# Attention sums issued as two adjacent eighths every four key scores

## The diff under test

Each tuple lists the steps for the pieces in order: key tile 0 first and second half, key tile 1 first and second half, and so on. The two halves of a key tile now share a step in both tuples.

```diff
-        PV_SLOTS = ((11, 12, 13, 15, 17, 19, 21, 23), (9, 11, 13, 15, 17, 19, 21, 23))
+        PV_SLOTS = ((12, 12, 15, 15, 19, 19, 23, 23), (11, 11, 15, 15, 19, 19, 23, 23))
```

## The program it belongs to

```python
q, k, v = (heads(xn @ W.T + b) for W, b in (Wq, Wk, Wv))      # 16 heads of 8
attn = softmax(einsum('bqhd,bkhd->bhqk', q, k) / sqrt(8)) * head_mask
x = x + einsum('bhqk,bkhd->bqhd', attn, v) @ Wo.T + bo
y = layernorm(x)
x = x + shared_ffn(y) + sum(gate[e] * ffn[e](y) for e in top2(softmax(y @ Wr)))
```

## The kernel as it stood

| what | before |
|---|---|
| median of 3 runs | 599.21 us (597.47 to 600.32) |
| the profiled execution's own time | 595.94 us |
| its span | 594.1 us |
| PE busy | 580.9 us, 98% |
| DVE busy | 496.3 us, 84% |
| ACT busy | 451.5 us, 76% |
| PE busy from 150 to 230 us | 78.79 of 80.00 us |
| DVE, ACT busy in that stretch | 74.91, 70.89 us |
| granted TensorE clock | 1.000 of full speed |

### Profiler output for the unedited kernel

One profiled execution on the slowest core, in us unless ns is written; L12 is line 12 of the kernel. 1 busy time (PEld: TensorE's weight loads), 2 busy tenths in 40 slices (PEclk: granted clock), 3 DMA queues, 4 the chain that ended last, 5 costly groups with the idle time before them and its releaser, 6 DMA issues.

```text
span 594.1 us, 20539 instructions
## 1 busy us (share of the span) xinstructions
PE 580.9 (98%) x7494; PEld 338.3 (57%) x7494; DVE 496.3 (84%) x1076; ACT 451.5 (76%) x961; POOL 280.5 (47%) x479
## 2 busy tenths in 40 slices
PE   7899999999999999999999999999999999999998
PEld 3444533334343334344334344456899999999966
DVE  8899999999998999999999999636477777777557
ACT  5888898988987988988988988985355666555551
POOL 7956521412732642642742742766745555555500
PEclk9999999999999999999999999999999999999999
DMA  6878565555666544544544542001322222222173
GB/s 179 229 250 261 163 146 137 137 158 157 170 147 168 140 106 105 130 108 106 139 108 115 122 106 68 22 29 60 76 63 69 71 69 64 71 71 71 42 288 146
DMA packets 55628, 72.28 MB, mean 122 GB/s; under 512 B 15626, under 2 KB 36234, under 8 KB 55546
## 3 DMA queue, kind: packets, MB, share of 16 engines
q1 hardware_dynamic: 51226, 62.29, 38.9%
q0 software_dynamic: 4320, 8.89, 4.6%
HBM read 50.44 MB, written 20.42 MB: 119 GB/s over the span
## 4 chain that ended last, share of the span: by engine, by line
PE 85%; DVE 5%; ACT 5%; issue 2%; POOL 2%; DMA 1%; SPq 0%; DVEq 0%; ACTq 0%; POOLq 0%
PE ps L1511 22%; PE ps L1526 18%; PE ps L1482 12%; PE ps L1729 11%; PE ps L1717 11%; PE ps L1665 2%; ACT probs L899 2%; PE ps L1478 2%; POOL slots L674 2%; DVE x_sb L1396 1%; PE ps L1451 1%; PE ps L1674 1%; PE ps L1546 1%; PE ps L1707 1%; DVE mx L1034 1%
## 5 line engine op out<-in xcount | busy, mean ns | idle before, releaser
L1034 DVE TENSOR_REDUCE mx<-ps 128x2 f32<-128x1024 f32 x256 | 306.0, 1214 | 16.3 <-PE ps L1482 10.7
L899 ACT ACTIVATE probs<-ps 128x512 f32<-128x512 f32 x512 | 296.7, 601 | 28.3 <-PE ps L1511 9.9
L1511 PE MATMUL ps<-q_op,k_op 128*32 128x512 bf16 x2048 | 198.4, 383 | 1.9 <-issue 1.2
L1526 PE MATMUL ps<-probs,v_op 128*32 128x256 f32 x2048 | 156.8, 380 | 0.0
L955 ACT ACTIVATE probs<-ps,b_cur 128x128 f32<-128x128 f32 x284 | 80.9, 368 | 59.8 <-PE ps L1717 59.0
L780 POOL DMA_INDIRECT results<-rest,row_id x71 | 71.5, 1008 | 65.9 <-DVE rest L1336 47.4
L1511 PEld LDWEIGHTS ps<-q_op,k_op 128*32 128x32 bf16 x2048 | 55.0, 95 | 73.8 <-ACT probs L899 37.4
L674 POOL DMA_INDIRECT slots<-route_sb,slot_u x64 | 64.5, 1007 | 56.4 <-ACT probs L899 48.3
L1526 PEld LDWEIGHTS ps<-probs,v_op 128*32 128x32 f32 x2048 | 63.6, 109 | 28.4 <-issue 3.2
L1729 PE MATMUL ps<-k_op,probs 128*128 128x128 f32 x568 | 75.1, 275 | 0.0
L1717 PE MATMUL ps<-xn,qk 128*128 128x128 f32 x568 | 75.0, 275 | 0.0
(11 more groups left out here) (176 smaller groups left out, 599.3 us busy)
## 6 DMA issues: line engine op xcount, KB each, us to landing
q_op<-q_scr SPq DMA_DIRECT2D x96, 96.0 KB
k_op<-k_scr SPq DMA_DIRECT2D x96, 96.0 KB
w_sb<-in_W SPq DMA_DIRECT2D x18, 256.0 KB, 3.2
probs<-slots SPq DMA_DIRECT2D x71, 64.5 KB, 1.9
qk<-q_scr SPq DMA_DIRECT2D x76, 48.0 KB
qk<-k_scr SPq DMA_DIRECT2D x76, 48.0 KB
q_scr<-w_sb SPq DMA_DIRECT2D x8, 384.0 KB, 3.8
k_scr<-w_sb SPq DMA_DIRECT2D x8, 384.0 KB, 4.1
```

The costliest lines, as they stand in the source:

```text
L899: nc.scalar.activation(probs[:, i, j, :], ps[:, BANK["key", b, hg, s], :], ACT.Exp, scale=float(D) ** -0.5).then_inc(s_exp, 1)
L1034: nc.vector.reduce_max(mx[:, slot % 2, :].rearrange("p (h x) -> p x h", h=2)[:, p, :], ps[:, bank:bank + 2, :], AX.X).then_inc(s_max, 1)
L1511: last = nc.tensor.matmul(ps[c, bank, :], k_op[hg][:, j, P * i + c.start:P * i + c.stop], q_op[hg][:, j, :], start=True, stop=True)
L1526: last = nc.tensor.matmul(ps[32 * j:32 * j + 32, BK_O, cols], v_op[:, hg, i, j, :], probs[:, i, j, cols], start=(hg % 2 == 0 and i == 0 an ...
```

## Expected

The prediction took TensorE to bound attention, with the pattern's time unchanged. At most 1 us saved by joining stood against 1 to 2 us lost to VectorE, giving 600.0 us, with 597.0 to 604.0 holding 8 times in 10.

## Measured

The edit cost 0.67% of the run time.

| what | before | after |
|---|---|---|
| median, all runs | 597.47 us (595.64 to 600.32, 15 runs) | 601.57 us (600.85 to 603.23, 15 runs) |
| ratio to before | | 1.0067, 95% interval 1.0052 to 1.0082 |
| the profiled execution's span | 594.1 us | 599.5 us |
| attention, first to last key score, profiled | 347.22 us | 351.36 us |

The kernel is slower by 0.67%, about 4.0 us, a change clear of the scatter of the runs (the fastest of 15 after took 600.85 us, the slowest of 15 before 600.32).

What follows compares the result with a forecast made beforehand.

Steps and rivals of the forecast that it cites:

- the case within 0.5%: Whole kernel: the time after differs from the time before by no more than 0.5% either way; chance 0.66.
- the one beyond it on the slow side: Whole kernel: slower than before by over 0.5%; chance 0.22.
- TensorE sets the pace, and joined pieces cost two single ones: Attention: TensorE runs without a gap and switches cost nearly nothing, so four steps take 2.58 us in either order.
- The saving of up to 1 us that was allowed for joining them: Attention: 128 joined pairs of sums save at most some 0.01 us each, 1 us in all.
- ScalarE catches up, four exponentials in 2.16 us under the 2.58 of the period: Attention, score banks: four key scores come within about 1.7 us, yet ScalarE's four exponentials fit the 2.58 us period.
- VectorE is tighter, and the buffer's slack shrinks: Attention, row scores: two maxima take 2.43 of 2.58 us, pairs start unevenly, and slack shrinks by about 0.4 us.
- I allow 1 to 2 us over the kernel: Attention: VectorE's extra work, transposes and statistics, may now and then stop TensorE, 1 to 2 us in all.
- The strongest way to a slower kernel, 0.3 us in each of 32 groups, 608 us: Attention: lost slack becomes a stop of about 0.3 us per group, some 9 us, ending at 608 us.

## Review

### Why the prediction was right on the range and wrong on the likeliest case

The forecast was 600.0 us in a range of 597.0 to 604.0, with the greatest chance on a difference within 0.5%. Measured were 601.57 us against 597.47, a ratio of 1.0067 (1.0052 to 1.0082). The range held; the case within 0.5% did not come, the one beyond it on the slow side did. The time was missed by 1.6 us, the difference by more: the forecast stood on 599.21 us, the median of three runs of the kernel before, and so meant 0.8 us; the median of 15 runs is 597.47, and the difference was 4.1 us. That the three runs lay 1.7 us high was luck, and it hid half of the miss.

The main cause: when two pieces of sums stand together, the four key scores between them come in a burst, within 1.50 us instead of 1.94, and TensorE then waits longer in two places. By the start times in the traces one costs 0.37 and the other 0.22 of the 0.59 us that a steady sequence takes longer (44.81 against 44.22 us); taken away one behind the other, in this one order, they gave back 0.29 and 0.30 us, because TensorE, once it stops waiting in the first place, waits more in the second.

- **The bank of step 5, 0.37 us a sequence.** The transposition of the row maxima at step 7 takes the oldest of three score banks, and ScalarE still reads it until 1.69 us behind the key score of step 4; the weight load follows 0.11 us later. With the transposition issued behind the joined sums alone, a sequence took 44.52 us and the ratio to the kernel before was 1.0036 (1.0014 to 1.0058); the same move in the old order changed nothing (0.9987, 0.9969 to 1.0006). With it one step earlier, the wait passed to the next key score and a sequence took 45.17 us. The Trainium skill, "PSUM — Partial Sum Buffer", section "PSUM bank collisions raise a hardware error", has the rule to guard PSUM by bank and quadrant and not by address; this kernel guards by bank, so a small transposition waits for a whole exponential, and the steady 0.11 us between the exponential's end and the weight load agree with such a guard. Quadrants would not help here, as the exponential reads all of them.
- **Row scores that wait for maxima, 0.22 us a sequence, and 0.30 once the first wait is gone.** Row scores in a burst are 0.87 us apart and then 1.73, for a VectorE that needs 1.21 us each and has other work in the first two groups of a sequence. With maxima over half of the keys (687 ns each) and the transposition behind the sums, a sequence took 44.11 us, as did the old order with such maxima. That the old order gains 0.11 us by it shows that VectorE held TensorE a little even there; the joined order gains 0.41.

A third, small part is no wait: step 15 of the odd groups now has two pieces of sums instead of one, so one more piece, 0.4 us, stands behind the last key score of attention.

Point by point:

- **TensorE sets the pace, and joined pieces cost two single ones.** Right for the steady pattern: the period of four steps stayed at 2.60 us, the pair takes 0.86 us. The end of attention, with its extra piece, was not looked at (0.4 us). The saving of up to 1 us that was allowed for joining them is nil.
- **ScalarE catches up, four exponentials in 2.16 us under the 2.58 of the period.** True of the average (2.17 us after), and the wrong question. Key scores indeed never stopped for it in the steady pattern; but the extra matmul of step 7 takes a turn in the same ring of three banks, right behind the burst, and its own moment was not worked out. This is a step that failed: the sum put the wait for a score bank at nothing, and it costs 0.37 us a sequence, the larger part of the loss.
- **VectorE is tighter, and the buffer's slack shrinks.** The mechanism was right, seen at step 12 of the first group and step 2 of the second of each sequence.
- **"I allow 1 to 2 us over the kernel."** For VectorE, for which it was meant, the size holds: 0.22 us in seven sequences is 1.5 us. It fell short because it had to stand for everything: the bank's 0.37 x 7 = 2.6 us and the 0.4 us at the end of attention were in no term. With the saving of up to 1 us that did not come set against it, the forecast was left at 0.8 us over its base, and 4.1 us were measured.
- **The strongest way to a slower kernel, 0.3 us in each of 32 groups, 608 us.** It came at half of that size: the cost is 0.59 us per four groups, about 0.15 us a group, though not the same in each.

With a piece of sums put back at step 11 of the even groups, beside the moved transposition, the wait at step 12 went and 0.20 us of it came back at step 2 of the next group (ratio 1.0036 as without): a late engine is met at the next place.

Open: about 1.8 us between the two kernels with short maxima in the first three sequences (134.32 against 132.55 us in the profiled executions), for the most part in waits that differ as much between executions of other kernels; and how the 0.59 us would divide if the maxima were made short first and the transposition left in its place.

### What to carry to other kernels

Where one engine sets the pace and two others follow with little slack, evenly spread work is worth more than tidy order: grouping saves nothing if switches are free (compare a matmul behind its own kind with one behind the other kind first), and it bunches what the buffers have to hold. When an order changes, go through each user of a shared ring of banks at its own moment, the rare ones too, and compare it with the end of the last reader; average rates do not show it. And ask of a wait that goes away whether it comes back at the next meeting point, as it did here within one group.

### What the runs showed of the hardware

ScalarE with work waiting starts an exponential of 128 x 512 about 0.49 us behind the one before it, though each is recorded at 0.60 us: three in a row, begun at 208.26 us, took 1.58 us. So the busy time of ScalarE fell from 35.06 to 32.38 us of 40 with 65 instructions in each, 58 and 57 of them exponentials, in the windows before and after (columns as below):

```profile
150.00:190.00 40.00, 38.83 (x598) 15.03 (x600) 37.03 (x53) 35.06 (x65) 19.43 (x44) 1.00 0.65 166
```

```profile
150.00:190.00 40.00, 39.01 (x594) 14.63 (x586) 35.79 (x51) 32.38 (x65) 19.52 (x44) 1.00 0.58 156
```

The burst makes more of the records overlap, and a falling busy share here is no relief. The Trainium skill, "ScalarE: Activation LUTs", section "What ACT_TABLE_LOAD costs", says that back-to-back ACTIVATEs overlap by about 93 ns; the trace agrees roughly, with 0.60 less 0.49 = 0.11 us.

In the profiled execution of the old order with the transposition behind the sums, TensorE sat idle for 3.22 us at the start of a sequence, and the granted clock fell to 0.50 of full speed, the lower of its two levels (1.2 of 2.4 GHz), until some time in 186 to 190 us. Windows (stretch, length, busy us with counts of PE, PEld, DVE, ACT, POOL; granted clock, DMA share, GB/s), and the chain:

```profile
172.00:178.00 6.00, 6.00 (x116) 2.44 (x109) 6.00 (x15) 5.62 (x11) 2.93 (x7) 1.00 0.85 188
178.00:182.00 4.00, 0.78 (x32) 0.31 (x18) 0.42 (x1) 0.36 (x2) 1.51 (x7) 0.81 0.58 153
182.00:186.00 4.00, 4.00 (x36) 1.24 (x36) 2.16 (x2) 2.17 (x4) 0.61 (x2) 0.50 0.55 158
186.00:190.00 4.00, 4.00 (x51) 1.16 (x47) 2.79 (x4) 2.93 (x7) 0.43 (x1) 0.83 0.06 16
190.00:194.00 4.00, 4.00 (x60) 1.50 (x62) 4.00 (x6) 3.51 (x7) 0.03 (x1) 1.00 0.40 124
```

```profile
178.28 3.22 issue
181.50 0.62 PE ps L1511 x4
...
185.57 0.85 PE ps L1526 x8
186.42 0.43 PE ps L1511 x4
...
187.72 0.43 PE ps L1526 x8
188.15 0.22 PE ps L1511 x4
```

A piece of sums takes 0.85 us at the low level and 0.43 at the high one. The two sequences that hold this took 47.55 and 46.79 us instead of 45.50 and 44.22, 4.6 us in all: 2.05 us because the stop is that much longer than the one at the same place in the kernel before, and 2.57 us for the slow clock behind it. That is more than the whole effect under study, in one execution, and it is why the comparison rests on the undisturbed sequences and on medians. The Trainium skill, "TensorE: Matmul & The Clock Gate", section "What's actually happening", gives these two levels with idleness as the cause of the lower one; the trace agrees, with 0.50 granted behind a stop of 3.22 us.
